# Source and destination rows awaited, turned, stored and released separately in the first stretch of a graph network

### What is the reference?

```python
def gat_layer(x, W, attn_l, attn_r, bias, src, dst, num_nodes):
    H, D = attn_l.shape
    feat = (x @ W).reshape(num_nodes, H, D)
    el = jnp.sum(feat * attn_l[None], axis=-1)
    er = jnp.sum(feat * attn_r[None], axis=-1)
    e = jax.nn.leaky_relu(el[src] + er[dst], NEG_SLOPE)
    m = jax.ops.segment_max(e, dst, num_segments=num_nodes)
    ee = jnp.exp(e - m[dst])
    s = jax.ops.segment_sum(ee, dst, num_segments=num_nodes)
    alpha = ee / s[dst]
    ...
x = _layernorm(x + gnn0(x, src, dst, ...), axis=-1)      # 2 GAT layers, 128 -> 4x16 -> 128
x = _layernorm(x + gnn1(x, edge_index, W, b), axis=-1)
x = _layernorm(x + gnn2(x, edge_index, edge_attr, ...), axis=-1)
x = _layernorm(x + gnn3(x, edge_index, W, att, b), axis=-1)
```

### What was edited?

Each group's destination gathers count on a semaphore of their own (`a_to`), and the four things that hung on all eight gathers hang on four. SP's store and DVE's moments wait for source rows only. PE turns the source rows, counts, and then waits for the destination rows and turns them; `a_tr` and `a_xT` count twice per group. ACT copies the source bank, then waits for the destination rows, starts their store, and copies the second bank (before, the store was started ahead of both copies). POOL waits for the source half of a slot (first turn, moments, source store) before the source gathers, and for the destination half (second turn, destination store) before the destination gathers.

```diff
-            "in": (4, {"a": 2 * GT * 16, "c": GT * 16, "e": GT * 16, "g": GT * 16}),
+            "in": (4, {"a": GT * 16, "c": GT * 16, "e": GT * 16, "g": GT * 16}),
...
-            "tr": (1, {"a": 1, "b": 1, "d": 1, "e": 1, "h": 1}),
+            "tr": (1, {"a": 2, "b": 1, "d": 1, "e": 1, "h": 1}),
...
-                need(pool, "a_tr", g + 1 - RING)
+                need(pool, "a_tr", 2 * (g - RING) + 1)
                 need(pool, "a_seen", g + 1 - RING)
-                slot_done(pool, "a_out", i, j, 16, 1)
                 slot_done(pool, "a_src", i, j, 16, 1)
                 gather(pool, lambda c: ring[:, j, 0, c, :], x, SRC, g, S(f"a_in{j}"))
-                gather(pool, lambda c: ring[:, j, 1, c, :], x, DST, g, S(f"a_in{j}"))
+                need(pool, "a_tr", 2 * (g - RING) + 2)
+                slot_done(pool, "a_out", i, j, 16, 1)
+                gather(pool, lambda c: ring[:, j, 1, c, :], x, DST, g, S(f"a_to{j}"))
             at_tiles(step)
+
+        def gathered_dst(eng, g):
+            eng.wait_ge(S(f"a_to{g % RING}"), (g // RING + 1) * GT * 16)
...
# a_sync
-                    gathered(sp, "a", g, 2 * GT * 16)
+                    gathered(sp, "a", g, GT * 16)
                     sp.dma_start(edge_row(xsrc_e, g), ringf[:, j, 0, :]).then_inc(S(f"a_src{j}"), 16)
...
             def turn(g):
-                gathered(pe, "a", g, 2 * GT * 16)
-                need(pe, "a_xT", g)
                 for n in range(2):
+                    if n:
+                        gathered_dst(pe, g)
+                    else:
+                        gathered(pe, "a", g, GT * 16)
+                    need(pe, "a_xT", 2 * g - 1 + n)
                     for c in range(GT):
                         ins = nc.tensor.transpose(bank[2 + n][:, c * P:(c + 1) * P], ring[:, g % RING, n, c, :],
                                                   ident[:])
-                ins.then_inc(S("a_tr"), 1)
+                    ins.then_inc(S("a_tr"), 1)
...
-                need(pe, "a_xT", g + 1)
+                need(pe, "a_xT", 2 * g + 2)
...
             def columns(g):
                 s, j = g % 2, g % RING
-                gathered(a, "a", g, 2 * GT * 16)
-                a.dma_start(edge_row(xd_e, g), ringf[:, j, 1, :]).then_inc(S(f"a_out{j}"), 16)
-                need(a, "a_tr", g + 1)
                 need(a, "a_mm", g - 1)
                 for n in range(2):
-                    ins = nc.scalar.activation(xT[:, s, n, :], bank[2 + n][:], ACT.Copy)
-                ins.then_inc(S("a_xT"), 1)
+                    if n:
+                        gathered_dst(a, g)
+                        a.dma_start(edge_row(xd_e, g), ringf[:, j, 1, :]).then_inc(S(f"a_out{j}"), 16)
+                    need(a, "a_tr", 2 * g + 1 + n)
+                    nc.scalar.activation(xT[:, s, n, :], bank[2 + n][:], ACT.Copy).then_inc(S("a_xT"), 1)
...
             def seen(g):
-                gathered(v, "a", g, 2 * GT * 16)
+                gathered(v, "a", g, GT * 16)
```

### Where does the old version spend its time?

How to read it: one execution, slowest core, us unless ns; L and a number is a source line. 1 busy time by engine, 2 the same in 40 slices (tenths; PEclk the granted TensorE clock), 3 DMA queues, 4 the chain that set the end, 5 groups by cost and what they waited for, 6 DMA issues and landing times.

```text
span 2378.3 us, 31752 instructions
## 1 busy us (share of the span) xinstructions
PE 1831.9 (77%) x7812; PEld 1238.1 (52%) x7812; DVE 1672.8 (70%) x6502; ACT 1075.7 (45%) x2966; POOL 1383.0 (58%) x1389
## 2 busy tenths in 40 slices
PE   2998999994467768377556667999994999869983
PEld 1988988984342322266455554666562222245552
DVE  5644444438868976599789885999893666678773
ACT  0322222221556656155445554666564555524332
POOL 5777777750016777100277760777675777637776
PEclk9766555566778888555588877999996555556555
DMA  5655555536457766144487763443533999823440
GB/s 115 194 162 152 158 159 154 155 110 239 162 194 248 227 199 189 53 149 151 133 235 215 211 194 90 134 132 125 163 108 113 359 349 315 282 67 100 135 133 29
DMA packets 273498, 403.75 MB, mean 170 GB/s; under 512 B 98887, under 2 KB 115424, under 8 KB 273060
## 3 DMA queue, kind: packets, MB, share of 16 engines
q1 hardware_dynamic: 216108, 308.88, 39.8%
q0 software_dynamic: 43904, 76.05, 12.2%
q10 hardware_dynamic: 13304, 16.80, 2.0%
HBM read 223.76 MB, written 185.49 MB: 172 GB/s over the span
## 4 chain that ended last, share of the span: by engine, by line
POOL 18%; DVE 13%; issue 11%; ACT 8%; PE 4%; DMA 2%; POOLq 1%; SPq 0%; DVEq 0%; ACTq 0%
POOL ring L680 9%; POOL out_dram L686 4%; POOL big L680 4%; DVE stats L696 4%; ACT outr L742 3%; DVE G L1215 3%; ACT big L1940 2%; DMA ring<-x_t,idx 2%; DVE z L2010 1%; DVE mv L705 1%; DVE z L1667 1%; ACT big L1948 1%; ACT hT L1926 1%; PE bank L1683 1%; PE bank L1679 1%
## 5 line engine op out<-in xcount | busy, mean ns | idle before, releaser
L680 POOL DMA_INDIRECT ring<-in_x_dram,idx x392 | 378.3, 965 | 137.3 <-issue 117.7
L742 ACT ACTIVATE outr<-z,rn 128x128 f32<-128x128 f32 x784 | 322.7, 483 | 297.7 <-DMA out_dram<-outr,idx 104.6
L680 POOL DMA_INDIRECT ring<-x_t,idx x280 | 267.2, 954 | 303.5 <-SPq L313 208.9
L680 POOL DMA_INDIRECT ring<-hidden_e,idx x196 | 195.7, 999 | 231.6 <-DVE idx L1541 166.4
L686 POOL DMA_INDIRECT x_t<-outr,idx x196 | 235.3, 1201 | 160.7 <-ACT outr L742 114.9
L686 POOL DMA_INDIRECT out_dram<-outr,idx x196 | 194.9, 994 | 102.3 <-issue 58.8
L2071 PE MATMUL bank<-DB,z 20*128 20x512 f32 x196 | 201.3, 1129 | 22.1 <-DVE outr L1516 6.4
L1683 PEld LDWEIGHTS bank<-W_s,G 65*128 65x128 f32 (+1 forms) x784 | 166.3, 313 | 66.5 <-issue 64.1
L1082 DVE BATCH_NORM_STATS2 stats<-ring 128x6 f32<-128x128 f32 x196 | 42.7, 281 | 218.7 <-DMA ring<-in_x_dram,idx 218.5
L1215 DVE TENSOR_TENSOR_SCAN G<-cont,G,bank 128x512 f32<-128x512 uint8 (+1 forms) x144 | 179.5, 1247 | 7.4 <-PE bank L1752 4.9
L1683 PE MATMUL bank<-W_s,G 65*128 65x128 f32 (+1 forms) x784 | 183.8, 411 | 0.4 <-DVE G L1215 0.4
(11 more groups left out here) (404 smaller groups left out, 4445.1 us busy)
## 6 DMA issues: line engine op xcount, KB each, us to landing
hT<-in_x_dram SPq DMA_DIRECT2D x194, 256.0 KB
x_t<-outr SPq DMA_DIRECT2D x98, 256.0 KB
ring<-x_e SPq DMA_DIRECT2D x98, 256.0 KB, 4.2
x_t<-xload SPq DMA_DIRECT2D x48, 512.0 KB, 3.0
xsrc_e<-ring SPq DMA_DIRECT2D x49, 256.0 KB, 2.7
xd_e<-ring ACTq DMA_DIRECT2D x49, 256.0 KB
ring<-xsrc_e SPq DMA_DIRECT2D x49, 256.0 KB, 4.2
x_t<-xT SPq DMA_DIRECT2D x49, 256.0 KB
```

Source lines behind the costliest of these rows:

```text
L680: nc.gpsimd.indirect_dma_start(to(c), None, table, bass.IndirectOffsetOnAxis(ap=idx[:, kind, (g + 1) * GT + c:(g + 1) * GT + c + 1].bitcas ...
L742: ins = nc.scalar.activation(to[:, k, :], frm[:, k, :], ACT.Identity, bias=sc[:, k, 1:2], scale=sc[:, k, 0:1])
```

### How long did it take before?

| | |
|---|---|
| time, median of 3 runs | 2381.34 us (2380.41 to 2382.59) |
| profiled execution, own time | 2380.07 us |
| its span in the trace | 2378.3 us |
| first gather to the last instruction of stretch a | 21.06 to 535.30 us |
| PE busy, share of the whole span | 77% |
| DVE busy | 70% |
| POOL busy | 58% |
| mean granted TensorE clock | 0.695 of full speed |

### What happened to the run time?

New time over old: 0.9983, so close to no change.

The changed kernel takes 2377.68 us (median of 40 runs, 2370.33 to 2384.37), against 2381.6 us (2376.51 to 2385.47) for 40 runs of the kernel before. The ratio is 0.9983, with a 95% interval of 0.9978 to 0.9988: between 2.9 and 5.2 us faster, 4.0 us at the middle. The runs of one kernel lie 9 to 14 us apart, so the two profiled executions (2380.07 and 2378.2 us) can only show part of this difference, and the rest of this text keeps apart what one execution shows and what many do.

The account below looks back on a forecast made before the run. The prediction took POOL's back-to-back gathers to set the end of the first stretch, so only its two ends could pay: 2381.3 - 1.2 (head) - 0.8 (tail) = 2379.3 us, between 2374 and 2384 us.

Parts of the forecast that it names:

- POOL sets the pace and waits for nothing: First stretch, 60 to 440 us: POOL starts gathers back to back, 294 gaps of 0.3 us, one real wait of 1.5 us.
- The count of gathers and their cost stay: First stretch: 48 gathers per 60 us piece, 1.25 us each, 10 us per group of eight, unchanged by the change.
- The head: Start of the fifth group: POOL's 1.5 us wait falls to 0.3 us as the source half frees sooner, about 1.2 us.
- The tail: End of the first stretch: half the transposes, 1.0 of 1.92 us, done before the last rows land; perhaps 0.8 us counts.
- The other side: PE in the first stretch: 0.15 us lost per group, 49 groups end 7 us later, 2388 us; slower by over 0.2%: 0.06.
- The sum: Whole kernel: 2381.3 us less 1.2 us at the head and 0.8 us at the tail gives 2379.3 us.

### Why was the prediction right in direction and half in size?

The forecast was 2379.3 us, 2 us faster, for a change that is bounded by POOL and can pay only at the two ends of the first stretch. The time is 2377.68 us, 4 us faster (2.9 to 5.2 us by the interval), a ratio of 0.9983 and so within the 0.2% that was given 0.84, but near its edge. The stated range of 10 us had room for a term that was missing from the sum, so the time in the range doesn't speak for the terms.

The main cause of the gain, as far as traces show it: POOL's back-to-back gathers set the end of the first stretch, and in the full kernel the change lets them run to their end 2.0 us sooner (last gather at 516.82 us, before 518.83 us). A little over half of that, 1.1 us, comes from fewer collisions with DVE's 16-bit passes, and the other 0.9 us from the start of the fifth group. Behind the gathers a part of PE's turns, the transposes of gathered rows, is out of the tail. This accounts for 2.4 us between two executions; the rest of the 4 us is not located.

**POOL sets the pace and waits for nothing.** Right. After, its gaps are still 0.3 us (289 of them between 60 and 440 us with no releaser), and the long waits of DVE, ACT and PE for rows cost nothing. In a kernel that ends behind the first stretch (the stretch alone, in what follows), putting POOL's old waits back left the time at 534.08 us, against 534.41 us.

**The count of gathers and their cost stay.** This step failed. The count stays, the cost doesn't. A gather takes 0.94 us undisturbed, and up to 1.2 us where it meets one of DVE's passes that build the histogram's one-hot matrices. The change moved these passes, and from the first gather of the fifth group to the last one the time shrank from 455.5 to 454.4 us in the two full traces, and from 455.4 to 453.7 us with the stretch alone. With the passes made for four groups only, the form before and the changed one both took 448.2 us. Which of the moved waits moved the passes is less sure: DVE waits for four gathers and not eight before them, but with only PE's turns put back behind one wait the trace has 455.3 us again. So a term of 1.1 to 1.7 us was missing from the sum; the mean gather of 965 ns, read beside a minimum of 0.94 us, was the sign of it.
**The head: a wait of 1.5 us falls to 0.3 us, about 1.2 us.** Half right for the full kernel: the fifth group's first gather starts 0.93 us sooner, but only 0.65 us of it come from the wait, which fell from 1.49 to 0.84 us and not to 0.3 us, since the landing of the source rows' store now ends it. The other 0.3 us are shorter gathers ahead of it, which the forecast did not have. It hangs on the start, though: in the kernels that end behind the stretch, whose gathers begin 1 us later, no form waits there.

**The tail: 1.0 us of turns done ahead, of which 0.8 us counts.** The mechanism holds where PE waits for the last rows: four turns fewer behind the landing are worth about 0.9 us at 1.2 GHz. That was so in two of the four traces with the turns split, the full kernel's among them. In the other two PE was late and the split gained at most 0.3 to 0.5 us, by an estimate of when the rows landed. In the two full traces only 0.36 us show, as the tail before had about 4 us of the high clock in it and the tail after little.

**The other side, PE behind or the clock lower for longer.** It didn't come, and the clock went the other way. With PE's turns split, the granted clock averaged over the stretch alone was 0.683 to 0.706 in five runs and 0.692 to 0.710 in five more with POOL's waits put back; with all eight turns in one block it was 0.659 to 0.681 (before) and 0.666 to 0.681 (only the turns put back). Without the histogram's passes it was 0.709 to 0.725 split and 0.667 to 0.683 in one block. The full kernel's went from 0.698 (18 runs) to 0.704 (42 runs). PE works in shorter pieces with other waits between them; why that leads to the higher clock was not isolated. As POOL sets the pace, the clock can pay directly only in the tail, which took 11.5 us mostly at 2.4 GHz against 15.8 to 17.5 us mostly or wholly at 1.2 GHz. A clock higher by 0.03 on a scale from 0.5 to 1.0 is 6% more time at the high level; times 5 us that is 0.3 us on average, an estimate that takes the tail to be like the rest of the stretch.

That estimate may be low. Two of the four traces with split turns have the short tail (11.5 and 11.6 us, against 16.1 and 16.4 us), and none of the four with eight turns behind one wait (15.8 to 17.5 us); four of each don't tell whether that is the change or luck. The times speak for a small share: ten runs of the stretch alone with the turns split average 533.9 us and ten without 535.8 us, and of these 1.9 us the gathers' pace explains about 1.6 us in the traces. Ten runs of each leave this open by 1 us or more.

**The sum.** The forecast had 1.2 + 0.8 = 2.0 us. From the traces it is 0.9 (head) + 1.1 to 1.7 (gathers) + 0.3 to 0.9 (turns done ahead) + 0.3 (clock, estimated) = 2.6 to 3.8 us, against 4.0 us measured (2.9 to 5.2 us). This is not a measured sum: each term comes from a few executions, and the two profiled ones are only 1.9 us apart, as the later stretches gave back 0.5 us of the 2.4 us. Five runs of each form of the stretch alone (medians 536.06 and 534.41 us) agree with it but are too few to settle a microsecond, and five of each without the histogram's passes (means 529.3 and 528.8 us) leave 0.5 us to the turns and the clock together. Whether the later stretches, whose code is the same, have a share on average was not measured.

### What carries over to other kernels?

Where GpSimd issues DMAs back to back and sets the end, look at the spread of one issue and not only at its mean: here the distance between mean and minimum was time that another engine cost, and it moved when that engine's steps moved. Splitting a wait in the middle of such a stretch gained the consumers nothing here, as the next group came no sooner; look at the first refill, the last landing, and at what runs beside the issues. For one microsecond in a kernel that scatters by ten, cut out the stretch and read distances between marks in the trace, and compare tails only at the same granted clock, and only once you have seen whether the engine there was waiting or late.

### What did the runs show of the hardware?

- DVE's 16-bit TENSOR_SCALAR passes lengthened a gather's issue from 0.94 us to between 0.96 and 1.2 us; without them 349 gathers averaged 943 ns, where 343 gathers had averaged 964 ns. Moment and aggregate instructions beside a gather left it at 0.94 to 0.96 us.
- A gather that was already under way when a group's passes began mostly stayed at 0.94 us, and one that started among them mostly didn't: over 0.955 us took 2 of 136 of the first kind and 306 of 375 of the second, in six traces behind the 66th microsecond.
- The level of TensorE's clock in the last 15 us of a stretch changes between kernels of nearly the same work and is worth 4 to 6 us there (tails of 11.5 and 11.6 us with most of it at 2.4 GHz, 15.8 to 17.5 us with most or all of it at 1.2 GHz), as much as the 4 to 8 us by which the stretch alone scatters.
- Letting PE turn four tiles of a group before it waits for the other four, with the same PE instructions in the same order, raised the mean granted clock of the stretch from about 0.67 to 0.70 (0.666 to 0.681 with one wait, 0.683 to 0.706 with two, five runs each).
